# A decoder layer: values through memory, one transfer for the maximum rows, another order of ScalarE's copies, and the units' loop written out

**Profiler page.** How to read it: one execution, slowest core, us unless ns; L and a number is a source line. 1 busy time by engine, 2 the same in 40 slices (tenths; PEclk the granted TensorE clock), 3 DMA queues, 4 the chain that set the end, 5 groups by cost and what they waited for, 6 DMA issues and landing times.

```text
span 1610.7 us, 31816 instructions
## 1 busy us (share of the span) xinstructions
PE 1319.2 (82%) x8766; PEld 902.0 (56%) x8767; DVE 856.5 (53%) x2341; ACT 629.0 (39%) x1387; POOL 399.2 (25%) x431
## 2 busy tenths in 40 slices
PE   3656878878878788788788888589999999999990
PEld 1223444444444344444444444379999999999990
DVE  1535666767677667667677674433333333333325
ACT  0024445445444454445455455132323333332322
POOL 3001131222221222222213122232322323232222
PEclk7678999999999999999999999789999999999995
DMA  4122222212211212212122125422222222222215
GB/s 121 44 93 69 83 87 58 84 61 64 83 55 63 83 56 72 77 57 90 55 63 86 48 95 202 186 64 37 39 36 36 36 36 36 36 37 35 39 20 215
DMA packets 96359, 114.19 MB, mean 71 GB/s; under 512 B 36161, under 2 KB 72257, under 8 KB 94113
## 3 DMA queue, kind: packets, MB, share of 16 engines
q1 hardware_dynamic: 82512, 94.36, 18.4%
q0 software_dynamic: 13776, 19.09, 6.8%
HBM read 55.17 MB, written 27.47 MB: 51 GB/s over the span
## 4 chain that ended last, share of the span: by engine, by line
PE 53%; SPq 22%; DVE 9%; issue 8%; DMA 4%; ACT 2%; DVEq 0%; POOL 0%; ACTq 0%; POOLq 0%
PE p_pv L845 15%; SPq L446 11%; PE p_pm L832 8%; PE p_pe L832 8%; SPq L460 6%; PE p_pm L777 4%; PE p_pv L804 4%; PE p_pz L655 4%; DVE b_nmx L1152 3%; DMA b_halves<-b_arena 3%; PE p_pz L709 2%; PE p_pz L754 2%; SPq L465 1%; SPq L451 1%; PE p_pz L821 1%
## 5 line engine op out<-in xcount | busy, mean ns | idle before, releaser
L944 ACT ACTIVATE b_arena<-p_pe 128x1024 f32<-128x1024 f32 x256 | 261.4, 1021 | 341.3 <-PE p_pe L782 341.2
L1152 DVE TENSOR_REDUCE b_nmx<-p_pm 128x2 f32<-128x1024 f32 x256 | 312.3, 1220 | 127.1 <-PE p_pm L777 127.0
L777 PE MATMUL p_pm<-b_halves 32*128 32x512 f32 x1024 | 197.5, 462 | 109.9 <-DMA b_halves<-b_arena 73.0
L845 PE MATMUL p_pv<-b_arena,b_kx 128*128 x1136 | 256.8, 380 | 0.0
L626 POOL DMA_INDIRECT sums<-b_vx,b_kept x71 | 144.5, 2035 | 356.3 <-DVE b_vx L1224 317.8
L845 PEld LDWEIGHTS p_pv<-b_arena,b_kx 128*128 128x128 f32 x1136 | 210.7, 190 | 25.5
L1224 DVE SCALAR_TENSOR_TENSOR b_vx<-p_pv,b_kept,b_bw 128x256 f32<-128x256 f32 x71 | 34.4, 484 | 303.9 <-PE p_pv L845 221.7
L782 PE MATMUL p_pe<-b_halves 32*128 32x512 f32 x1024 | 193.2, 454 | 1.6 <-ACT b_arena L944 1.3
L777 PEld LDWEIGHTS p_pm<-b_halves 32*128 32x128 f32 x1024 | 81.1, 193 | 197.6 <-issue 127.6
L564 POOL TENSOR_TENSOR b_rs<-b_ve,b_half 128x1 f32<-128x1 f32 x96 | 60.0, 625 | 454.3 <-DVE b_ve L996 453.5
L962 ACT ACTIVATE b_kx<-p_pm,b_b 128x128 f32<-128x128 f32 x288 | 82.0, 368 | 173.6 <-PE p_pm L832 173.6
(11 more groups left out here) (154 smaller groups left out, 1734.4 us busy)
## 6 DMA issues: line engine op xcount, KB each, us to landing
b_halves<-b_arena SPq DMA_DIRECT2D x128, 128.0 KB
b_arena<-in_w SPq DMA_DIRECT2D x16, 1024.0 KB, 6.2
b_xg<-sorted_x SPq DMA_DIRECT2D x71, 129.0 KB, 2.1
b_arena<-b_arena SPq DMA_DIRECT2D x512, 8.5 KB, 1.8
b_halves<-b_arena SPq DMA_DIRECT2D x32, 256.0 KB
b_phi<-in_phi SPq DMA_DIRECT2D x32, 256.0 KB, 3.4
b_arena<-in_xt SPq DMA_DIRECT2D x32, 128.0 KB, 2.5
b_arena<-in_ct SPq DMA_DIRECT2D x32, 128.0 KB, 2.5
```

The costliest lines, as they stand in the source:

```text
L777: done = nc.tensor.matmul(pm[:, i, :], q[peak.r][r, j * P:j * P + P], k[peak.r][r, :], start=first, stop=last)
L845: last = nc.tensor.matmul(pv[:, o.r % 2, 0:E], hidden[o.r % 2][:, c * P:c * P + P], arena2[:, bass.ds(expert * (FC * E) + c * E, E)], star ...
L944: act.activation(prob[:, c0:c0 + 2 * S], pe_[:, :, :].rearrange("p a s -> p (a s)"), ACT.Exp, scale=0.25).then_inc(s_exp, 1)
L1152: dve.tensor_reduce(nmx[:, peak.r % 2, c0:c0 + NJ + 1:NJ], pm[:, :, :], AX.X, ALU.max, negate=True).then_inc(s_red, 1)
```

**Starting point.**

| | before |
|---|---|
| median of 3 runs | 1604.7 us (1603.23 to 1614.04) |
| the profiled execution, its own time | 1612.49 us |
| its span in the trace | 1610.7 us |
| PE busy | 1319.2 us (82%) |
| DVE busy | 856.5 us (53%) |
| ACT busy | 629.0 us (39%) |
| POOL busy | 399.2 us (25%) |
| PE / DVE / ACT busy, 500 to 900 us | 329.09 / 277.50 / 195.76 us |
| PE busy, 1130 to 1611 us | 441.05 of 481 us |

**Computes.**

```python
x = _layernorm(x + _L0_attn_ref(x, ...))      # 16 heads of 16; own add and layer norm inside
x = _layernorm(x + _L0_xattn_ref(x, ctx, ctx, phi, phi, phi, ...))   # one head of 256, additive phi
x = _layernorm(x + _L0_ffn_ref(x, ...))       # 8 experts, top 2
...
# self attention: 16 heads of D = 16
Q = (x @ wq + bq).reshape(B * H, S, D)        # a plain reshape: a head holds S/16 rows of x
K = (x @ wk + bk).reshape(B * H, S, D)
V = (x @ wv + bv).reshape(B * H, S, D)
attn = softmax(einsum('bqd,bkd->bqk', Q, K) / sqrt(D))
out = einsum('bqk,bkd->bqd', attn, V).reshape(B, S, E) @ wo + bo + x      # then layer norm, gamma, beta
...
# cross attention
att = einsum('bsd,btd->bst', q @ Wq.T + bq, k @ Wk.T + bk) * 256 ** -0.5
att = att + beta_risk * phi_risk + beta_prio * phi_prio - beta_impl * phi_impl
out = einsum('bst,btd->bsd', softmax(att), v @ Wv.T + bv)
...
# experts: router, top 2, softmax of the two, gelu(x @ w1.T + b1) @ w2.T + b2, weighted sum
```

**Modification.** Four things are changed.

- **Values.** The 16 transfers that took a unit's values from `xv` to `vs` within the on-chip memory become one store of `xv` to a buffer in device memory (`values`) and, behind a wait for its landing, four loads from there. VectorE waits for the store before it overwrites `xv`.
- **Maximum rows.** The maxima are laid out by block j, then head and part, and transposed in four pieces of 8 rows instead of one of 32; ScalarE copies 8 x 512 instead of 32 x 128, and one transfer instead of eight puts them into `q_high`. The transfers of the rows of ones, and the one within `q_high`, go as one instead of two.
- **ScalarE's order.** The copy `x1t` goes ahead of the high parts, `x2t` from slot 4 to 3 and ahead of the second copy of `pl`, the cross keys `kx` from slot 6 to 5, the cross exponential `p5` from slot 10 to 8, the gate's exponential from slot 9 to 10.
- **Loop.** All 38 iterations are written out.

```diff
@@ -106,6 +106,7 @@
         sorted_x = nc.dram_tensor("sorted_x", (NE * REGION + P, XW), F32).ap()
+        values = nc.dram_tensor("values", (4, P, G * VW), F32).ap()
         sums = nc.dram_tensor("sums", (T + P, E), F32).ap()
@@ -167,8 +168,8 @@
         phi = sb("phi", [P, 4, S], F32)
         nmx = sb("nmx", [P, 2, 16], F32)
         mx = sb("mx", [P, 2 * HEADS * NJ], F32)
-        mx_parts = mx[:].bitcast(F32R).rearrange("p (h t j) -> p h t j", h=HEADS, t=2)
-        mrow = sb("mrow", [P, P], F32)
+        mx_parts = mx[:].bitcast(F32R).rearrange("p (j h t) -> p h j t", h=HEADS, t=2)
+        mrow = sb("mrow", [P, S], F32)
         ot = sb("ot", [P, S], F32)
         prec = sb("prec", [P, NJ * HEADS], F32)
         cx = sb("cx", [P, E], F32)
@@ -243,7 +244,7 @@
         osum = pv[:, 0, :]
         oq = pv[:, 1, :]
-        mrow_t = pv[:, 1, 0:P]
+        mrow_t = pv[:, 1, :]
         scores8 = pv[:, 1, 0:NE]
         prefix = pv[:, 1, NE:2 * NE]
         totals = pv[:, 1, 2 * NE:3 * NE]
@@ -264,6 +265,7 @@
         s_ones = sem("ones_rows_written")
         s_hd = [sem(f"halves_moved{g}") for g in range(4)]
         s_xm = sem("max_parts")
+        s_vd = sem("values_stored")
         s_vs = [sem(f"values_moved{g}") for g in range(4)]
         s_mxq = sem("max_scores")
         s_red = sem("max_reduced")
@@ -361,32 +363,20 @@
         SUMS = {8: (0, 1), 12: (2,), 0: (3,)}
         LEADS = dict(front=3, peak=2, row=1, soft=0, attn=-1, cross=-2, route=-3)
-        def stages(i):
-
-            return {name: Unit(i.base[name] if i.looped else 0, i.off + lead) for name, lead in LEADS.items()}
-
-        class Iteration:
-
-
-            def __init__(self, base, off):
-                self.base, self.off, self.looped = base, off, base is not None
-
-        def own(eng, b, most=6):
+        def stages(n):
+
+            return {name: Unit(0, n + lead) for name, lead in LEADS.items()}
+
+        def own(eng, b, most):
             copy = eng.alloc_register(f"stage_base{nc.next_id()}")
             eng.reg_mov(copy, b)
             return eng.snap(copy, min_val=1, max_val=most)
-        def run(eng, iteration):
-
-            for n in range(-3, 4):
-                iteration(stages(Iteration(None, n)), False)
-            with eng.Fori(1, 7) as b:
-                base = {name: own(eng, b) for name in LEADS}
-                for r in range(4):
-                    iteration(stages(Iteration(base, r)), r == 0)
-            for n in range(28, 35):
-                iteration(stages(Iteration(None, n)), n == 28)
+        def run(iteration):
+
+            for n in range(-3, UNITS + 3):
+                iteration(stages(n))
         def run_tiles(eng, iteration):
...
@@ -435,30 +425,26 @@
                     if f.first():
                         sp.wait_ge(s_k, NCONST)
                         for g in range(4):
-                            for t in range(2):
-                                sp.dma_start(k_low[g][1 + 2 * t:P:RT, :].bitcast(F32), turned[0][0:HEADS, :]).then_inc(s_ones, 16)
+                            sp.dma_start(k_low[g][1:P:D, :].bitcast(F32), turned[0][0:2 * HEADS, :]).then_inc(s_ones, 16)
                     sp.wait_ge(s_q32, at(2 * f.n + 2))
                     sp.nop(nofuse=True)
                     if not (f.among_first(4)):
                         sp.wait_ge(s_pv, at(16 * f.n - 48))
-                    for hh in range(HEADS):
-                        for g4 in range(4):
-                            sp.dma_start(vs[HT * g4:HT * g4 + HT, f.r, hh, :],
-                                         xv[HT * hh:HT * hh + HT, 4 * g4:4 * g4 + 4, :].rearrange("p g w -> p (g w)")).then_inc(s_vs[f.r], 16)
+                    sp.dma_start(values[f.r], xv.rearrange("p g w -> p (g w)")).then_inc(s_vd, 16)
                     if not (f.among_first(4)):
                         sp.wait_ge(s_qkt, at(16 * f.n - 48))
-                    for t in range(2):
-                        sp.dma_start(q_high[f.r][1 + 2 * t:P:RT, :].bitcast(F32), q_high[f.r][5 + 2 * t:P:RT, :].bitcast(F32)).then_inc(s_hd[f.r], 16)
+                    sp.dma_start(q_high[f.r][1:P:D, :].bitcast(F32), q_high[f.r][3:P:D, :].bitcast(F32)).then_inc(s_hd[f.r], 16)
                     sp.wait_ge(s_qkt_t, at(2 * f.n + 1))
                     sp.dma_start(q_both[f.r].bitcast(F32), turned[0]).then_inc(s_hd[f.r], 16)
                     sp.dma_start(q_high[f.r][0:P:2, :].bitcast(F32), turned[0][0:P:2, :]).then_inc(s_hd[f.r], 16)
+                    sp.wait_ge(s_vd, at(16 * f.n + 16))
+                    for g4 in range(4):
+                        sp.dma_start(vs[HT * g4:HT * g4 + HT, f.r],
+                                     values[f.r].rearrange("(h s) (g w) -> g s h w", s=HT, g=4)[g4]).then_inc(s_vs[f.r], 16)
                 u = st_["row"]
                 if u.real():
                     sp.wait_ge(s_mrow, at(u.n + 1))
-                    for h in range(HEADS):
-                        for t in range(2):
-                            sp.dma_start(q_high[u.r][RT * h + 1 + 2 * t:RT * h + 2 + 2 * t, :].bitcast(F32).rearrange("o (m q) -> o m q", q=P),
-                                         mrow[(2 * h + t) * NJ:(2 * h + t + 1) * NJ, :]).then_inc(s_mr[u.r], 16)
+                    sp.dma_start(q_high[u.r][1:P:D, :].bitcast(F32), mrow[0:2 * HEADS, :]).then_inc(s_mr[u.r], 16)
                 if f.real():
                     sp.wait_ge(s_qkt_t, at(2 * f.n + 2))
                     for t in range(2):
@@ -473,19 +459,17 @@
                 for e in experts:
                     sp.dma_start(w2[:, e], a["w2"][e]).then_inc(s_w2, 16)
-            def with_weights(st_, entry):
-
-                iteration(st_, entry)
+            def with_weights(st_):
+
+                iteration(st_)
                 soft = st_["soft"]
-                if not soft.fixed():
-                    return
                 if 0 <= soft.off < 3:
                     load_w1(5 + soft.off)
                 if soft.off == UNITS - 3:
                     sp.wait_ge(s_vt, UNITS)
+                    sp.wait_ge(s_vd, 16 * UNITS)
                     for g in range(4):
-                        sp.wait_ge(s_hd[g], 112 * UNITS // 4)
-                        sp.wait_ge(s_vs[g], 256 * UNITS // 4)
+                        sp.wait_ge(s_hd[g], 96 * UNITS // 4)
                     load_w1(0, 1, 2)
                 if UNITS - 3 <= soft.off < UNITS:
                     sp.wait_ge(s_qkt, 16 * soft.off)
...
@@ -574,9 +558,9 @@
                     if not row.first():
                         pool.wait_ge(s_mt, at(row.n))
                     pool.nop(nofuse=True)
-                    pool.tensor_copy(mx_parts[:, :, 0, :], m).then_inc(s_xm, 1)
+                    pool.tensor_copy(mx_parts[:, :, :, 0], m).then_inc(s_xm, 1)
                     pool.wait_ge(s_xm, at(2 * row.n + 1))
-                    pool.tensor_tensor(mx_parts[:, :, 1, :], m, mx_parts[:, :, 0, :], ALU.subtract).then_inc(s_xm, 1)
+                    pool.tensor_tensor(mx_parts[:, :, :, 1], m, mx_parts[:, :, :, 0], ALU.subtract).then_inc(s_xm, 1)
                 for k in range(16):
                     if k == 3 and front.real():
                         pool.wait_ge(s_h, at(front.n + 1))
...
@@ -713,7 +697,9 @@
                         pe.wait_ge(s_c, at(attn.n + 1))
                     pe.wait_ge(s_xm, at(2 * row.n + 2))
                     pe.nop(nofuse=True)
-                    nc.tensor.transpose(mrow_t[0:32, :], mx[:], identf[:]).then_inc(s_mt, 1)
+                    for j in range(NJ):
+                        last = nc.tensor.transpose(mrow_t[0:2 * HEADS, j * P:j * P + P], mx[:, 2 * HEADS * j:2 * HEADS * j + 2 * HEADS], identf[:])
+                    last.then_inc(s_mt, 1)
                 if k == 8 and route.real():
                     pe.wait_ge(s_x2te, at(route.n + 1))
                     if row.real():
@@ -760,13 +746,13 @@
                 if peak.real():
                     if step == 0:
                         if peak.first():
-                            pe.wait_ge(s_ones, 128)
-                        pe.wait_ge(s_hd[peak.r], at(112 * peak.b + 112))
+                            pe.wait_ge(s_ones, 64)
+                        pe.wait_ge(s_hd[peak.r], at(96 * peak.b + 96))
                     if not (peak.first() and step == 0):
                         pe.wait_ge(s_red, at(8 * peak.n + step))
                 if soft.real():
                     if step == 0:
-                        pe.wait_ge(s_mr[soft.r], at(128 * soft.b + 128))
+                        pe.wait_ge(s_mr[soft.r], at(16 * soft.b + 16))
                     if not (soft.first() and step == 0):
                         pe.wait_ge(s_exp, at(8 * soft.n + step))
                 for q, k in ((q_both, k_high), (q_high, k_low)):
@@ -783,12 +769,8 @@
                             if last:
                                 done.then_inc(s_qkt, 1)
-            def iteration(st_, entry):
+            def iteration(st_):
```

(51 more changed lines are left out.)

**Effect.** Run time went down by 9.2%.

The kernel after takes 1459.29 us (median of 4 runs, 1458.32 to 1462.99) against 1605.91 us before in the same comparison: ratio 0.9083, 95% interval 0.9047 to 0.912.

The account below looks back on a forecast made before the run. TensorE's work and short waits were taken to bound the 32 attention units, SyncE's queue barely keeping pace. 70 us from units plus 20 from loop turns made 90 less than 1604.7: forecast 1515 us, range 1478 to 1560.

Parts of the forecast that it names:

- TensorE's work and its short waits bound the steady part: Attention stage, 32 units: TensorE does most work, waiting 1.8, 1.0 and 0.6 us a unit for cross keys, exponentials and halves.
- The queue gives only the 0.6 us a unit that TensorE waited: Attention units: about 19 fewer issues free some 11 us of SyncE's queue time, but only 0.6 us a unit is gained.
- my 2.2 us a unit: Attention stage: net 2.9 us a unit in the rows, 2.2 counted as VectorE and ScalarE come up behind; 32 units, 70 us.
- six turns give up to 29 us; I count 20: Loop turns: writing out the loop removes the jump where VectorE stood 3.70 us; up to 29 us, 20 counted.
- my sum: Whole kernel: 70 us from 32 attention units and 20 from the loop's turns, 90 us less than 1604.7.
- The stage of the experts: From about 1130 us to the end: forecast to stay as it was.
- The way to the other side: ScalarE waits for late producers, 1 us a unit, and instruction fetching stalls 3.7 us 32 times: 1640 us; chance of slower 0.02.

**Why the prediction had the direction and missed the size.**

**The main cause of the gain.** A ring here is a chain of work and waits that leads from one unit back to its own start in the next. Before, two rings of about the same length ran side by side: SyncE's queue (front projection, values written, some 21 us of issues and landing, next scores), and TensorE's own work with its waits for ScalarE. Each length was measured with the other ring shortened. With the new transfers and ScalarE's old order most units took 27.6 us. With the old transfers, the new order and three useless products ahead of TensorE's wait, so that its clock held, most took 27.7 to 28.4 us, and TensorE still waited for the queue in 11 of 14 units. With both rings shortened a unit takes 25.2 us. So the change shortens both, and neither alone gives the whole. In the written-out program the four combinations took 1598.8 us (old transfers, old order), 1543.1 (new transfers alone), 1639.6 (new order alone, one run) and 1459.3 (both). So the transfers are worth 56 us beside the old order and 180 us beside the new, and the order costs 41 us beside the old transfers and gives 84 beside the new ones. No run has the loop with only one of the two changed, and the maximum rows were not put back without the values.

**TensorE's work and its short waits bound the steady part: held.** Before it waited 1.8 us a unit for the cross keys, 1.0 for the cross exponential and 0.6 for the halves; after, none of the three is in the steady stretch, TensorE is busy 92% of it, and the plain unit, one without a stop in it, fell from 27.8 to 25.2 us. I had counted 2.2 us, after a discount for VectorE and ScalarE coming up behind; it was 2.6, 62 us over 24 units where I had 53. VectorE did come up: its maxima hold TensorE some 1.5 us a unit after the change.

**"The queue gives only the 0.6 us a unit that TensorE waited": this is the step that failed most.** That the queue keeps pace with TensorE just barely was right, but I read its wait in the steady part and applied it to all 32 units. In the first units TensorE has little to do, and the queue alone set the pace: between 20 and 160 us TensorE waited 48.9 us for the halves (the parts of queries and keys that the queue moves) before and 10.6 after, and unit 0 to unit 7 took 194.8 us before and 149.6 after. That is 45.2 us where my 2.2 us a unit gave 15. With all the old transfers put back the seven took 196.5 us, with only ScalarE's order put back 156.7. With only the values' 16 transfers put back, those seven units took 167.9 us and the steady unit still 25.2, so the number of issues costs where the queue's ring is the longer one and nothing where it is not.

**The clock adds to it.** In the early stretch, 40 to 160 us, the granted clock was 0.74 before and 0.89 after. With the old transfers and ScalarE's new order, TensorE's idle time, spread in the plain units before in pieces of up to 1.8 us, stood in one piece of about 4 us ahead of each unit's first scores; in the 6 us behind it the granted clock was 0.50 (1.2 GHz), the projection that starts the queue's ring took 3.4 us instead of 1.9, and a unit took 30.8 us. Three useless products in that wait brought the kernel from 1639.6 us (one run) to 1589.0 us. The 0.50 behind the 4 us wait gave way to 1.00 in the next 6 us. The Trainium skill, "TensorE: Matmul & The Clock Gate", section "Part 1: The HAM clock gate (the "warmup" mystery)", says that the array's clock is halved when the engine has been idle and comes back with sustained work; the trace's 0.50 and 1.00 agree. That the clock costs part of the first units' time is argued from the windows; no run here held the clock there.

**The written-out loop, "six turns give up to 29 us; I count 20": right in kind, too small.** Only five intervals between units hold a turn. Before, they took 32.7 to 34.7 us where the plain unit took 27.8, 29 us together, and a few other units, at 28.1 to 29.9 us, make up the rest: over the 24 intervals 97.4 us less 62 leaves 35. Putting the loop back alone costs 34.1 us: five intervals at 29.8 to 31.1 us against 25.4 to 25.6, and the other units 0.2 to 0.4 us longer than written out. Part of a turn's price is the clock: with the loop put back, TensorE waits for VectorE's maxima up to 3.5 us at a turn, each of those five intervals holds a stretch at a granted clock of 0.50 behind it, and the other units hold none. The Trainium skill, "Runtime: NRT & Kernel Launch", section "Instruction fetch mechanics", says that instructions are fetched ahead in sequence only, and that a jump out of the blocks at hand stalls the engine; VectorE's stops of 2.8 to 3.7 us at the turns agree. That fetching is what stops VectorE there was not tried. But the gain hangs on slack in the queue too: with old transfers and old order, writing out the loop gave 9 us, as the plain units became 1 us longer with single issues of up to 1.54 us and landings of up to 3.53 us. Why those grew stays open.

**Behind the last front projection** another 10.9 us went, of which my sum had 2; six more iterations run there. Most of it is ScalarE's order: from that projection to the end of the span the kernels with the old order take 700.4 to 702.1 us, and those with the new one 690.7 to 691.9, whatever the transfers and the loop. The stage of the experts stayed as forecast (PE busy 441.05 us in its last 481 us before, 437.67 in 477 after).

**The way to the other side did not come** (ScalarE standing at a late producer, and the written-out program stalling once a unit as the jump did). Its 1640 us is no sum of its terms either: 3.7 us 32 times against the 90 gained gives 1633 us, and 1665 with the 1 us a unit for ScalarE. In the kernel after, TensorE waits 1.2 us in 16 units for ScalarE's exponentials. Its waits with no releaser named, 0.8 us each ahead of a unit's first scores and 11.5 us in 16 units, end 0.1 us behind VectorE's reduction and are named as waits for it with the loop put back; so no stall of fetching shows in them, and the plain units are within 0.2 us of each other.

Added up on the two spans: 45.2 + 62 + 35 + 10.9 = 153 us, where I had 15 + 53 + 20 + 2 = 90.

**What to carry to other kernels.**

Read a pipeline's fill by itself: the wait that is small in the steady part can be the whole pace where the other stages are not yet running. Before counting a wait as gain, close every ring that runs beside it and compare lengths; where two are as long as each other, shortening one gives little, or loses when it gathers TensorE's idle time in one piece and the clock falls, while shortening both gives more than the sum (139 us against 56 and a loss of 41). A turn of a loop that five engines run cost 4 to 6 us here beside the other changes, the slower clock behind the stop included.

**What the runs showed of the hardware that was not expected.**

- A wait of 3.94 us ahead of the scores was followed by 6 us at a granted clock of 0.50 once a unit, where the next 6 us had 1.00, and 2.8 us of useless products in the wait were worth 50.7 us of 1639.6 (one run).
- With the loop alone written out, single issues of SyncE took up to 1.54 us where the loop's longest was 0.69 us, with the same median of 0.59 us. With the new order and only the values' 16 transfers put back they took up to 1.81 us, and the steady unit stayed at 25.2 us, as the queue has slack there.
- In the steady part, the units longer than their neighbours, by 1.7 us with ScalarE's order put back and by 4 to 6 us at the turns with the loop put back, were the only ones with a stretch at a granted clock of 0.50 in them.
